# Input normalisation, turn and token shift in halves of 256 tokens, with the lane order laid anew

## What was changed

The load of a sequence's rows becomes two loads of 256 tokens, each with a semaphore of its own. The steps "mean", "rstd", "rows" and "turn" of "pre" and the step "shift" of "qkv" are done once per half. The projections of the first two tiles wait for the first half of the shift alone, those of the last two for the second; the recurrence still waits for the whole. In layer 1 the source of the shift is "post", whose last step is not cut. The four `ORDER` strings are replaced; each holds the same lanes with the added steps.

```diff
 def qkv_steps():
-    s = [("shift",)]
+    s = [("shift", 0), ("shift", 1)]
...
-    "pre": [("mean",), ("rstd",), ("rows",), ("turn",)],
+    "pre": [(n, h) for h in range(2) for n in ("mean", "rstd", "rows", "turn")],
...
-    "dve": ("3spwpsp2su2pwupqpwruwxqrpspxpsuqr2srprpxrusrprqpsrsursrqpsrptusrstqr2trsp2rpstqtstuwtrpxsprsprqsuspr"
...
+    "dve": ("3sp3sw2psp2su2pswupqpswsruwxqrpsprsxrupsqs2prpxusrprqrpsrsursqrpsrptustsrqr2tsrpsrprtqtsutwtr2pxsprq"
...
             def load_x(b):
-                sp.dma_start(xin[b].rearrange("p t d -> p (t d)"), a["x_rows"][b]).then_inc(x_loaded[b], 16)
+                for h in range(2):
+                    sp.dma_start(xin[b][:, 2 * h:2 * h + 2, :], a["x_rows"][b][:, 2 * D * h:2 * D * h + 2 * D]\
+                                 .rearrange("p (t d) -> p t d", d=D)).then_inc(x_loaded[b][h], 16)
...
             def pre_does(b, s):
-                need(pe, pre, "dve", b, ("rows",), "n")
-                need(pe, pre, "act", b - 1, ("turn",), "c")
-                for t in range(NT):
+                h = s[1]
+                need(pe, pre, "dve", b, ("rows", h), "n")
+                need(pe, pre, "act", b - 1, ("turn", h), "c")
+                for t in (2 * h, 2 * h + 1):
...
-                if kind == "q" and t == 0:
-                    need(pe, f, "dve", b, ("shift",), "h")
-                    if b == 0:
+                if kind == "q" and t % 2 == 0:
+                    need(pe, f, "dve", b, ("shift", t // 2), "h")
+                    if b == t == 0:
                         pe.wait_ge(loaded[f"wqkv_{l}"], 16)
...
                 if s[0] == "mean":
-                    dve.wait_ge(x_loaded[b], 16)
-                    for t in range(NT):
+                    dve.wait_ge(x_loaded[b][s[1]], 16)
+                    for t in two:
                         last = V.bn_stats(in_parts[b][:, t, :], xin[b][:, t, :])
...
-                    V.tensor_tensor(in_y[b], in_inv[b], in_inv[b], ALU.mult).then_inc(FV, 1)
+                    V.tensor_tensor(in_y[b][:, at], in_inv[b][:, at], in_inv[b][:, at], ALU.mult).then_inc(FV, 1)
...
                     if l:
                         need(dve, post[0], "dve", b, ("y",), "x")
                     else:
-                        need(dve, pre, "act", b, ("turn",), "c")
-                    src = (x2s if l else xn0)[b % 2]
-                    V.tensor_copy(hsh[0:64, :], src[0:64, :])
-                    V.tensor_copy(hsh[64:P, 1:], src[64:P, 0:N - 1]).then_inc(FV, 1)
+                        need(dve, pre, "act", b, ("turn", h), "c")
+                    src, at, end = (x2s if l else xn0)[b % 2], 256 * h, 256 * h + 256
+                    V.tensor_copy(hsh[0:64, at:end], src[0:64, at:end])
+                    V.tensor_copy(hsh[64:P, max(at, 1):end], src[64:P, max(at, 1) - 1:end - 1]).then_inc(FV, 1)
```

More of the change, by code:

```diff
@@ L407 @@
 ORDER = {
[L408 to L416, removed]
-    "dve": ("3spwpsp2su2pwupqpwruwxqrpspxpsuqr2srprpxrusrprqpsrsursrqpsrptusrstqr2trsp2rpstqtstuwtrpxsprsprqsuspr"
-            "p2rupqpsrutrptrqpsrsrsursq2sr2trqrsrsrsr2trststp2s2pupspsuspq2spsusrspq2srxsp3surqr2sr2s3rq4r2s2gx4g"
-            "xv3gsv2gsgx3gvxgxgxgsgsxsx3gxsvsgsgsgvgx2gxs2gv2gx2sgv2gxsx2g2sxgvs2gs2gsgsxvsgvx3gxvgx3gv4gv3gxv4g"
-            "2vx2gv9gx2g2v2gvx5gv2gv3gv4gv3gv5gv4gv2gv4gv4gx2gv4gv3gv2gv3gxvgxv2xv"),
@@ L421 @@
-    "pool": ("upup2up2up2usp2usp2up2usps2up2usp2up2usp2u2supup2usp2u3xu2xpxu8x2v3xvxv2xsv2xvxvx4vx3vx2v2x2vxvx2v3x"
-            "2v2xvx6v"),
+    "pe": ("s2psu2pwupupuqswpuquprquqsrsqrxurusuqrsq2puqurprspurqrqprurqurpqurqrsruqrusurqtqtup2rpuqtrtrq2trqrtu"
+            "tqrstusu2pqurqrpspqsrqrupruprurqrpuquprutqsrqurtqrurquq2suqrurqrtrqrtrqtrqrtrsrtrtsts2pu2spspsupsupu"
+            "sqsuqpupur2qsrsqur2uxsqrqsrqsrusurqgrqr2grgrqrgrqg2rgrgs2gxgs2gxgx2gx2gv2gv2gsgxs3gxgsvxsxgsgxgsgxs"
+            "3g2x2gv3gsx3gsvgxvs3gxsgvgxgsv2gsxvgx2gv2gx2gx2gv3gv3gv3gvx2gvgv12g2v4gx2gv2gvgx4gv3gv4gv4gv3gv4gv3g"
+            "v4gv3gv4gv4gvgxgv4gv2gv3g6v"),
@@ new lines @@
+    "act": ("3spspus3p2u3pusqus2qupqpwupsqrququpqu2pqusrup2qpupqsqurqsquq3puqruquqpuq2tutpqsrpt2qtsqtutsrpqusquqp"
+            "upquq3p2qrupqu2pursquqpuqu2pqstsqru2quqptut2quqursqt2sqtr2qtqtr4s2pu2s3p2s2u3puquqsupsqpqpusq2s2u2qu"
+            "prsqsq4squqursqs2gqrqgq2gqgr2gs2gs3gs6gvgs3gs2g2s5gxgsgs3gv3gs2g2sx2gsgsvs2gs2gsgsvgsgsx5gv7gv6gv4gx"
+            "13gv3gv12gv7gv7gv7gv8gv6gv5gv2g2x2g2v"),
+    "dve": ("3sp3sw2psp2su2pswupqpswsruwxqrpsprsxrupsqs2prpxusrprqrpsrsursqrpsrptustsrqr2tsrpsrprtqtsutwtr2pxsprq"
+            "prsupsrps2rupqrptsurtprqpsr2srusq2strtrsrqr2s3r2trstst2p2s2pupspsuspq2spsusrpsqrp2sxu2srq2srsr2srsrq"
+            "5r2s2gx4gxv2gsv3gsgxgv2gx2gxgxgsxgsx2gsxgx2sv2gsgsg2x3g2vs4gv2sxgxs2g2s2gvsx2gsxvgv2sgsxgx2gv3gxgv3g"
+            "v5gv2gvxgxgv2gv11gxgvgvgv2gv4gx4gv2gvgv7g2v4gv6gvgv4gxgv5gv3gv2gv3gv3xgvxv"),
@@ L423 @@
+    "pool": ("upup2up2up2uspusup2up2u2sp3upups2up2usp2u2supup2ups2upu6xu8xvxv3xvxvs2xvx2vxvx3vx2vx3vx2vx2v2xv2xvxv"
+            "xv2x6v"),
 }
@@ L497, in build @@
         routing_loaded = sem("routing_loaded")
-        x_loaded, out_stored = [sem(f"x_{b}_loaded") for b in range(B)], sem("out_stored")
+        x_loaded, out_stored = [[sem(f"x_{b}_half_{h}_loaded") for h in range(2)] for b in range(B)], sem("out_stored")
         xt_loaded = [sem(f"xt_{b}_loaded") for b in range(B)]
@@ L801, in gru_does @@
                 else:
-                    need(pe, pre, "act", b, ("turn",), "c")
+                    need(pe, pre, "act", b, ("turn", 1), "c")
                     if b:
@@ L805, in gru_does @@
                     else:
-                        need(pe, pre, "act", B - 1, ("turn",), "c")
+                        need(pe, pre, "act", B - 1, ("turn", 1), "c")
                 if j == k == b == 0:
@@ L829, in turn_does @@
                     need_tile(pe, turn, "act", l, b, t, 1, "tk", "t")
-                    if t == 0:
-                        need(pe, qkv[l], "dve", b, ("shift",), "h")
-                        if b == 0:
+                    if t % 2 == 0:
+                        need(pe, qkv[l], "dve", b, ("shift", t // 2), "h")
+                        if b == t == 0:
                             pe.wait_ge(loaded[f"wqkv_{l}"], 16)
@@ L1120, in pre_does @@
                 if s[0] == "rstd":
-                    need(act, pre, "dve", b, ("mean",), "a")
-                    A(in_ln[b], in_var[b], ACT.Ln, bias=eps).then_inc(FA, 1)
+                    at = slice(2 * s[1], 2 * s[1] + 2)
+                    need(act, pre, "dve", b, ("mean", s[1]), "a")
+                    A(in_ln[b][:, at], in_var[b][:, at], ACT.Ln, bias=eps).then_inc(FA, 1)
                     need(act, pre, "act", b, s, "ln")
-                    A(in_inv[b], in_ln[b], ACT.Exp, scale=-0.5).then_inc(FA, 1)
+                    A(in_inv[b][:, at], in_ln[b][:, at], ACT.Exp, scale=-0.5).then_inc(FA, 1)
                 else:
                     need(act, pre, "pe", b, s, "t")
-                    A(xn0[b], bank_d, ACT.Copy, scale=-0.5).then_inc(FA, 1)
+                    part = slice(256 * s[1], 256 * s[1] + 256)
+                    A(xn0[b][:, part], bank_d[:, part], ACT.Copy, scale=-0.5).then_inc(FA, 1)
             def gru_does(b, s):
@@ L1363, in norm @@
                     if f is post[0] and b == 0:
-                        need(dve, pre, "dve", B - 1, ("rows",), "n")
+                        need(dve, pre, "dve", B - 1, ("rows", 1), "n")
                     V.tensor_copy(centred, bank).then_inc(FV, 1)
@@ L1378, in pre_does @@
             def pre_does(b, s):
-                FV = pre.sem["dve"]
+                FV, at = pre.sem["dve"], slice(2 * s[1], 2 * s[1] + 2)
+                two = range(2 * s[1], 2 * s[1] + 2)
                 if s[0] == "mean":
-                    dve.wait_ge(x_loaded[b], 16)
-                    for t in range(NT):
+                    dve.wait_ge(x_loaded[b][s[1]], 16)
+                    for t in two:
                         last = V.bn_stats(in_parts[b][:, t, :], xin[b][:, t, :])
@@ L1390, in pre_does @@
                     need(dve, pre, "act", b, s, "r")
-                    V.tensor_tensor(in_y[b], in_inv[b], in_inv[b], ALU.mult).then_inc(FV, 1)
+                    V.tensor_tensor(in_y[b][:, at], in_inv[b][:, at], in_inv[b][:, at], ALU.mult).then_inc(FV, 1)
                     need(dve, pre, "dve", b, s, "n1")
-                    V.scalar_tensor_tensor(in_y[b], in_var[b], EPS, in_y[b], ALU.add, ALU.mult).then_inc(FV, 1)
+                    V.scalar_tensor_tensor(in_y[b][:, at], in_var[b][:, at], EPS, in_y[b][:, at], ALU.add, ALU.mult).then_inc(FV, 1)
                     need(dve, pre, "dve", b, s, "n2")
-                    V.scalar_tensor_tensor(in_y[b], in_y[b], -3.0, in_inv[b], ALU.add, ALU.mult).then_inc(FV, 1)
+                    V.scalar_tensor_tensor(in_y[b][:, at], in_y[b][:, at], -3.0, in_inv[b][:, at], ALU.add, ALU.mult).then_inc(FV, 1)
                 elif s[0] == "rows":
```

(4 more changed lines are left out.)

## The program it belongs to

```python
xn = _layernorm(x, axis=-1)                    # x: (16, 512, 128)
s = _L0_attn_ref(xn, ...)                      # gated recurrence (GRU-like scan) over the sequence
g = _silu(_L0_ffn_ref(xn, ...))                # two layers of windowed attention + gated MLP
x = x + s * g
xn = _layernorm(x, axis=-1)
s = _L1_attn_ref(xn, ...)                      # global attention, 16 heads, softmax over the query axis
g = _silu(_L1_ffn_ref(xn, ...))                # mixture of 8 experts, top 2
x = x + s * g

# in each layer of _L0_ffn_ref, 8 heads of 64, windows of 64 tokens:
def shift_token(t):                            # the upper 64 features come from the token before
    t1, t2 = jnp.split(t, 2, axis=-1)
    t2 = jnp.pad(t2, ((0, 0), (1, 0), (0, 0)))[:, :-1]
    return jnp.concatenate([t1, t2], axis=-1)
qkv = shift_token(x) @ wqkv                    # then l2norm of q and k, rotary with xpos, attention
```

## The kernel as it stood

| what | before |
|---|---|
| time, median of 3 runs | 443.56 us |
| the profiled execution's own time | 441.63 us |
| span of its slowest core (core 2) | 439.8 us |
| spans of the eight cores | 436.1 to 439.8 us |
| PE busy | 384.9 us (88%) |
| DVE busy | 328.9 us (75%) |
| ACT busy | 306.5 us (70%) |
| POOL busy | 161.1 us (37%) |

### Profiler output for the unedited kernel

The page is one execution under the profiler, slowest core; times in us unless marked ns, Lnnn a source line. Parts: engine busy times, 40 slices in busy tenths (PEclk is TensorE's granted clock), DMA queues, the critical chain, the costliest instruction groups (busy, mean ns, idle before and its releaser), DMA issues. The chain is left out here.

```text
span 439.8 us, 7654 instructions; the slowest of 8 cores (436.1 to 439.8 us)
## 1 busy us (share of the span) xinstructions
PE 384.9 (88%) x2751; PEld 203.3 (46%) x2751; DVE 328.9 (75%) x661; ACT 306.5 (70%) x697; POOL 161.1 (37%) x155
## 2 busy tenths in 40 slices
PE   1898979977999988878787799999999998998996
PEld 0365656653565656423444565456444332722222
DVE  3788999978998998677876436968967723777973
ACT  2327586579557769748666556998896897799872
POOL 1355555523258623015367802506302200246110
PEclk9869999989999999999999899999999999999999
DMA  7970000000000000000003383544724210233201
GB/s 197 331 212 1 3 0 2 2 1 1 1 1 2 1 0 2 1 0 0 2 0 103 104 269 120 149 115 123 206 86 155 90 38 0 72 89 78 68 1 48
DMA packets 17045, 29.43 MB, mean 67 GB/s; under 512 B 6352, under 2 KB 9552, under 8 KB 16880
## 3 DMA queue, kind: packets, MB, share of 16 engines
q1 hardware_dynamic: 13824, 18.07, 14.7%
q0 software_dynamic: 3184, 10.88, 8.3%
HBM read 22.78 MB, written 6.16 MB: 66 GB/s over the span
## 5 line engine op out<-in xcount | busy, mean ns | idle before, releaser
L1806 POOL TENSOR_TENSOR vsc<-vrow,rinv 128x256 f32<-128x256 f32 x30 | 19.5, 650 | 106.0 <-DVE rinv L1595 97.9
L1582 DVE TENSOR_REDUCE nmax<-pb 128x1 f32<-128x512 f32 x64 | 42.5, 680 | 6.7 <-PE pb L747 6.2
L1195 ACT ACTIVATE scratch<-pb,stat 128x128 f32<-128x128 f32 x128 | 36.5, 375 | 13.7 <-DVE stat L1503 13.6
L747 PE MATMUL pq<-wqkv,vrow 128*128 128x512 f32 x64 | 36.9, 675 | 5.9 <-DVE scratch L1474 3.2
L1772 POOL COPY vb<-va 128x512 f32<-128x512 f32 x12 | 7.5, 628 | 67.1 <-ACT va L1177 67.1
L1762 POOL TENSOR_TENSOR scratch<-scratch 128x1024 f32<-128x1024 f32 x11 | 25.9, 2358 | 16.8 <-DVE scratch L1474 16.7
L747 PE MATMUL o_bank<-ex,vsc 128*64 128x512 f32 x128 | 31.0, 605 | 0.2
L1582 DVE TENSOR_REDUCE nmax<-pq 128x1 f32<-128x512 f32 x32 | 21.8, 682 | 11.2 <-PE pq L747 11.2
L747 PE MATMUL pb<-vb,scratch 128*64 128x65 f32 x256 | 21.6, 227 | 3.5 <-DVE scratch L1516 1.7
L747 PEld LDWEIGHTS pb<-vb,scratch 128*64 128x64 f32 x256 | 17.3, 137 | 15.0 <-issue 10.3
L870 PE MATMUL pb<-const,scratch 128*128 128x128 f32 x128 | 20.2, 281 | 4.2 <-ACT scratch L1195 4.2
(11 more groups left out here) (349 smaller groups left out, 1062.3 us busy)
## 6 DMA issues: line engine op xcount, KB each, us to landing
parts_store<-side SPq DMA_DIRECT2D x8, 384.0 KB
network<-in_network SPq DMA_DIRECT2D x2, 789.0 KB, 13.3
wqkv<-in_wqkv SPq DMA_DIRECT2D x2, 768.0 KB, 12.1
qs<-parts_store SPq DMA_DIRECT2D x16, 96.0 KB
ks<-parts_store SPq DMA_DIRECT2D x16, 96.0 KB
w_global<-in_global SPq DMA_DIRECT2D x1, 1280.0 KB, 19.7
qs<-parts_store SPq DMA_DIRECT2D x16, 64.0 KB
ks<-parts_store SPq DMA_DIRECT2D x16, 64.0 KB
```

The costliest lines, as they stand in the source:

```text
L747: return pe.matmul(o, l, r, start=start, stop=stop, skip_group_check=True)
L1195: last = A(prob[u % 2][:, r, :], sims[:, P * r:P * r + P], ACT.Exp, bias=top[:, r:r + 1])
L1582: V.tensor_reduce(nmax[:, c % 8:c % 8 + 1], s_bank[c % 4], X, ALU.max, negate=True).then_inc(GV, 1)
L1806: G.tensor_tensor(vsc[:, w % 2].rearrange("p (m a) d -> p m a d", a=2), vrow[:, m:m + 2, 2 * V1 * p:2 * V1 * (p + 1)].rearrange("p m (a d) ...
```

## A guess before measuring

It took a lone chain to bound the start, VectorE to be nearly full from 30 to 60 us, TensorE to bound the late stretch. 1.6 won, 0.9 lost, up to 0.5 won: about -1.2, so 442.3 us, range 438.0 to 446.5.

## Measured

Change in run time: +1.4%.

The changed kernel takes 451.39 us (median of 4 runs, 447.17 to 455.28), the kernel before 443.82 us beside it: ratio 1.0135, 95% interval 1.0093 to 1.0176. It is slower by 1.35%. Ratios leave out executions that were disturbed (the cores of one die over 1% longer than the other's at a lower clock, or the whole over 1.5% above the kernel's fastest; here that of 455.28 us); medians are of all executions.

The account below looks back on a forecast made before the run.

Parts of the forecast that it names:

- can shift waits either way by a few microseconds: Late stretch, 360 to 400 us: the new order moves waits in either direction; counted as nothing in the sum.
- the unlikely opposite: Late global attention: new order puts steps ahead of their inputs, VectorE's extra operations fully paid, 446.5 us; over 1% slower 0.14.
- the halves, put at 1.2 us won: Whole kernel: net of gains at the start and in layer 1 against VectorE's added work, about -1.2 us, 0.3%.
- First shift near 8.4 us, first projections two microseconds sooner: Kernel start: halved statistics, turn's copy and shift end the first shift near 8.4 instead of 10.62 us, projections two microseconds sooner.
- First rotation near 14.2 instead of 15.20: Kernel start: tables' products hold VectorE until about 13.7, then the second half's shift, about 0.5; rotation 1.0 us sooner.
- 0.9 us lost on VectorE by the halves' repeated small operations, from 30 to 60 us: Busy VectorE stretch: sequence 1's repeated rstd operations cost 0.6 us and the split shifts 0.3.
- Layer 1 up to 0.5 us won: Layer 1: halves free the first projection some 0.4 us sooner, twice, partly hidden; up to 0.5 us won.
- Late stretch bound by TensorE: From 360 to 400 us: TensorE is busy 37.13 of 40 us and gets no less work.

## Looking back

### Why the prediction was wrong

The forecast was 442.3 us and a small gain; measured are 451.4 us, 1.35% slower than before and above the range.

**What decided it.** In the main, the new order of the lanes made the kernel slower. The old kernel with only the new order, whole steps and not one instruction added, takes 450.35 us (ratio 1.0132, 1.0099 to 1.0165); the halves with the old interleaving take 446.4 us (1.0048, 1.0023 to 1.0073). Added, these are 1.8%, where the change has 1.35%; the intervals are too wide to say whether they add up. On the mean core the two are closer: the last output store comes 3.8 us later with the order alone, 3.1 with the halves alone, 4.0 with both. The prediction put the order into its sum at nothing ("can shift waits either way by a few microseconds") and named its loss only as the unlikely opposite, at 446.5 us. That is the step that failed: an order of four engines laid anew is a change of its own, and it cost more here than the halves it was laid for. The rest of the sum failed as well: the halves, put at 1.2 us won, lose about 2 us (0.48%) when they stand side by side, and win nothing at the start where the new order spreads them.

**How the order costs it.** The traces show three costs between the last rotation (near 224 us) and 300 us. No run parts them cleanly.

The first is a wait behind puts. In the new order GpSimd's last product for the windowed layers comes behind six puts to the experts' store, and TensorE waits 1.9 to 2.0 us for it on cores 0 to 3. With the product moved ahead of the puts these four cores take 42.1 to 43.3 us from the last rotation to the first score of the global attention, in place of 45.0 to 45.1.

The second is the larger one on the slowest core of the profile, core 7. On the four cores of one die VectorE waits for scores whose matmuls are long over by their modelled ends, while GpSimd issues its puts. On core 7 after, the modelled end is 239.74 us and the reduction of the scores starts at 244.86, with no row to say why:

```profile
244.86 1.29 DVE L1510 TENSOR_REDUCE stat<-pb 128x4 f32<-128x512 f32 x2 [5.40 <-remote]
```

The kernel before has this too, but shorter, and it is longer with the order alone, without any halves. VectorE's wait there, and the stretch from the last rotation to the first score, by die ("late" marks the die that has the wait):

| | late die | VectorE's wait, us | stretch, late die, us | stretch, other die, us |
|---|---|---|---|---|
| before | cores 0 to 3 | 1.2 to 2.3 | 44.1 to 45.0 | 42.1 to 43.1 |
| after | cores 4 to 7 | 1.5 to 5.4 | 46.4 to 51.5 | 45.0 to 45.1 |
| only the new order, no halves | cores 0 to 3 | 1.5 to 3.9 | 46.8 to 48.9 | 44.9 to 46.5 |
| halves, old interleaving | cores 0 to 3 | 1.8 to 2.2 | 44.1 to 46.0 | 41.6 to 43.7 |

In all four executions of the changed kernel the slowest core is one of cores 4 to 7, and in all four with the order alone one of cores 0 to 3. TensorE falls idle behind this wait and then gets half its clock. The stretches on core 7 after:

```profile
242.00:246.00 4.00, 0.00 (x0) 0.00 (x0) 1.14 (x2) 0.41 (x2) 3.43 (x4) 0.81 0.15 53
246.00:250.00 4.00, 3.12 (x7) 1.22 (x7) 2.05 (x5) 1.85 (x5) 3.30 (x4) 0.50 0.11 33
250.00:254.00 4.00, 2.69 (x23) 1.74 (x22) 1.73 (x4) 1.71 (x3) 3.46 (x5) 0.83 0.80 177
```

and on the slowest core before:

```profile
242.00:246.00 4.00, 1.65 (x18) 0.74 (x18) 3.22 (x4) 2.75 (x7) 3.68 (x3) 1.00 0.07 20
246.00:250.00 4.00, 3.73 (x21) 3.34 (x22) 1.45 (x3) 2.09 (x4) 3.09 (x4) 0.68 0.65 208
250.00:254.00 4.00, 3.88 (x71) 2.45 (x71) 0.90 (x3) 1.19 (x2) 2.43 (x4) 0.89 0.61 115
```

(length; busy us of PE, PEld, DVE, ACT, POOL with instructions; granted clock, DMA share, GB/s). TensorE is idle for all of 242 to 246 us after, where it was busy 1.65 us, and the clock behind is 0.50, 1.2 GHz, where it was 0.68. Core 7 takes 51.5 us from the last rotation to the first score, 42.8 before; from there to the last store 168.6, 167.3 before.

The third is late keys. The projections of the global attention come later, and their fourth store is issued at 253.3 to 260.8 us instead of 246.1 to 248.2, now behind all of GpSimd's first loads for the experts. On seven cores it takes 8.7 to 10.0 us from issue to landing; before, it took 3.4 to 3.6 us on the four cores whose trace has its landing. So the first loads of queries and keys start at 262.7 to 265.6 us, where they started at 249.7 to 252.1 us, and the third pair of them, with a load of the experts' weights among it, takes 8.2 to 13.1 us instead of 5.7 to 7.4. TensorE's own waits for keys between 224 and 300 us:

```profile
PE pq L749 <- DMA ks<-parts_store: 3.4, 2, 1.9
PE pq L749 <- DMA ks<-parts_store: 1.1, 1, 1.1
```

(total us, times, longest; core 4, then core 7 after). Core 4, as slow as core 7, takes 46.5 us to the first score (42.1 before) and 173.5 from there to the last store (167.1 before); on core 7 the keys are a small part. With the order alone the slowest core waits 4.2 us for keys, and the clock behind is 0.50 at 292 to 296 us and 0.64 at 296 to 300. The Trainium skill, "TensorE: Matmul & The Clock Gate", section "HAM oscillation — how this bites in real kernels", describes a wait for DMA behind which TensorE works throttled; the trace agrees, with 0.50 and 0.64 granted behind that wait for keys. Which cores meet the long waits differs from core to core, so two of eight ended 10 us late while the others ended within 6.2 us of the best.

**What stays open.** No single step of the order has been shown to be the one. Of the changed kernel, with the query and key projections of the first sequence put back to their old places: 452.4 us. The whole order put back from the last rotation on: 453.4 us, with a wait of 9.4 us on GpSimd at the seam, and no wait of TensorE for keys between 230 and 300 us on any core. GpSimd's product moved ahead of the puts: 453.5 us, although the four cores free of other waits ended at 436.2 to 440.0 us. Four matmuls put into TensorE's hole behind the puts, to hold the clock: 451.4 us. GpSimd's order behind the puts put back, and with it the loads of the experts' weights: 452.8 us; the third pair of key loads then landed in 6.0 to 9.0 us, but TensorE waited for the second pair, and the end of the kernel grew by 4.5 us. Where one of these took its own wait away, another took its place or stayed. That the order costs the time is shown. That it does so by the three costs above is read from the traces and not shown by a run that wins the time back, and the late results on one die, the largest piece on the slowest core, were put to no run at all.

**First shift near 8.4 us, first projections two microseconds sooner: failed.** On the slowest core (7 after, 2 before) the first shift ends at 11.19 us and the projections start at 11.24, half a microsecond later than before (10.62 and 10.68). The statistics did come early (rows ready at 6.07), but two loads of the input now stand ahead of the constants, whose load landed at 6.95, and TensorE needed another 2.54 us until its first turn at 9.49. With the constants' load between the halves the first turn came at 7.7 us on the mean core, as before the change. Before the change, too, TensorE could hardly have begun sooner: the constants' landing plus 2.54 us, the shortest time from there to its first turn, lay 0 to 0.5 us ahead of that turn on the eight cores, 0.2 on core 2. So there was at most half a microsecond for earlier statistics to win. The prediction read the chain load, statistics, rows, turn off the timeline and didn't ask when the turning engine would be free to start.

**First rotation near 14.2 instead of 15.20: failed.** It started at 16.53 us on the slowest core, 16.19 on the mean core (before 14.94); with the constants in time at 14.89, still nothing won. Both things that the rotation waits for stand behind the second half: on core 7 VectorE does the second shift just ahead of it (to 16.49), and ScalarE squares the first k projection at 15.77, behind its copy of the second half's turn, which waited for TensorE until 15.49. The prediction counted 0.5 us for the second shift and nothing for the turn that it waits for.

**0.9 us lost on VectorE by the halves' repeated small operations, from 30 to 60 us: right direction, too small.** From the first rotation of sequence 0 to that of sequence 1 the mean core takes 41.5 us instead of 39.6, a loss of 1.9 us; with the halves alone 41.3, 1.7 us. VectorE was busy 28.12 of 30 us there. The order alone, with no operation added, takes 41.1, so the order has a part in it too, and how much is VectorE's added work stays open.

**Layer 1 up to 0.5 us won: failed.** From sequence 1's first rotation to that of layer 1 the time rose from 66.97 to 67.35 us (66.76 with the halves alone). The 2.0 us won behind it (102.36 to 100.32 us up to the last rotation) belong to the order, as the order alone has them (100.33), and the next stretch, to the first score, loses 2.9 (43.65 to 46.58).

**Late stretch bound by TensorE: right, and no help.** From 360 to 400 us TensorE is busy 39.20 us (before 37.13). Most of the loss lies ahead of it, at 224 to 300 us, a stretch of which the prediction read no row. It did name late steps of the global attention as the way to a loss, and priced it at 3 us; 7.6 were measured.

### What to carry to other kernels

When a change brings a new order of the engines, time the new order with the old work first: here it alone lost as much as the whole change. Ask of each load and store that the order moves what else the DMA engines carry at its new time, and read every core and not one, because the metric takes the worst of eight. Before two chains are compared, see how far back each reaches: here one began at 1.66 us and the other at 361.90. At the start, look for when each engine is free for its first work before shortening what feeds it.

### What the runs showed of the hardware

- A semaphore increment that TensorE's queue does by itself takes about 0.15 us: behind the landing of the constants (6.95 us) the 16 increments at the head of its program lie 0.15 us apart, and its first turn starts at 9.49. On all eight cores, before, after and with the constants' load between the halves, TensorE's first turn comes 2.54 to 3.07 us behind the constants' landing and never sooner.
- Loads issued by SyncE are slowed by loads issued by GpSimd: the same pair of query and key loads took 5.7 to 7.4 us before, without a load of weights among it, and 8.2 to 15.7 us with one, in the changed kernel and with the order alone. A store of the projections took 3.4 to 3.6 us ahead of such loads and 8.7 to 10.0 us close behind them (3.8 us on the core where it came 7 us behind them). The Trainium skill, "DMA: Bandwidth & Descriptors", section "Issuing engines are not separate DMA queues", says that DMAs of the different issuing engines run on the same 16 DMA engines and interleave; the traces agree, as the pair's landing fell to 6.0 to 9.0 us when GpSimd's order with the weights' loads was put back.
- On one die of a run, TensorE's results come later than the modelled ends of its matmuls while GpSimd issues its indirect DMAs. On core 7 after, the semaphore of the last score matmul is raised 5.1 us behind its modelled end (239.74 us), shortly before the sixth of six puts in a row ends (245.02); on cores 0 to 3 of the same run it is raised within 0.03 us. In the kernel before the lag is 1.4 to 2.7 us on cores 0 to 3, and VectorE has no such wait on the others. Which die it is differs from run to run. What holds the results wasn't found, and no run tried it.
